# Diffusion layer: eight Euler steps against a polynomial in the adjacency, and the order of work in attention

### Which function is being tuned?

```python
def _L2_gnn_ref(x, adj_mx, alpha_train, w, d, fc_in_w, fc_in_b, vt):
    N_STEPS = 8
    x0 = jax.lax.stop_gradient(x)
    h = jnp.einsum('bnd,ed->bne', x, fc_in_w) + fc_in_b
    alph = jax.nn.sigmoid(alpha_train)[:, None]
    d_clamped = jnp.clip(d, 0.0, 1.0)
    w_eff = w * d_clamped @ w.T
    dt = jnp.float32(SPATIAL_SCALE / N_STEPS)

    def euler_step(h, _):
        ax = jnp.einsum('nm,bmd->bnd', adj_mx, h)
        f = alph * 0.5 * (ax - h) + h @ w_eff - h + x0
        return (h + dt * f, None)
    h, _ = jax.lax.scan(euler_step, h, None, length=N_STEPS)
    return h
...
x = x + _L2_gnn_ref(_layernorm(x, axis=-1), adj, ...)
```

### What was edited?

The eight steps are one linear map of the normalised input z, a polynomial of degree 8 in the scaled adjacency A with 128x128 coefficients. A set-up computes the square and the cube of A, the nine coefficients M and the part that comes from the bias. Per batch, z is multiplied by A and by its square (`spread`), the three are combined with M in groups of three (`mix`), and two products with the cube (`leap`) join the groups. Batches now run one by one, each with the front part of the next in between. The input product with `fc_in` is folded into M. Weights that only earlier layers need are put in a memory scope of their own, which ends before the diffusion, and are loaded later in the initial order. In attention two key and query products, an `attend`, the copy of the sums and half of the masks change places.

```diff
-                def step_high(j, q, s):
...
-                    pe.wait_ge(hF_low[q].sem, hF_low[q].done(j, s + 1))
-                    matmul_halves(pe, R[q][:, :], (W.high[:, :], W.low[:, :]),
-                                  (hF_parts[q].high[:, :], hF_parts[q].low[:, :]), True, False)
-                    pe.wait_ge(hT_high[q].sem, hT_high[q].done(j, s + 1))
                     for m in range(T):
-                        pe.matmul(R[q][:, :], hT_parts[q].high[:, m, :], A_t.high[:, m, :],
-                                  start=False, stop=False)
-                        pe.matmul(R[q][:, :], hT_parts[q].high[:, m, :], A_t.low[:, m, :],
-                                  start=False, stop=False)
...
-                    for s in range(STEPS):
-                        step_high(j, 0, s)
-                        turn(j, 1, s)
-                        step_low(j, 0, s)
-                        step_high(j, 1, s)
-                        turn(j, 0, s + 1)
-                        step_low(j, 1, s)
...
+                def spread(b, k):
+                    pe.wait_ge(zs_low.sem, zs_low.done(b))
                     for m in range(T):
+                        ins = matmul_halves(pe, (Z1, Z2)[k - 1][:, :], (zp.high[:, m, :], zp.low[:, m, :]),
+                                            (A[k - 1].high[:, m, :], A[k - 1].low[:, m, :]), m == 0, m == T - 1)
+                    ins.then_inc((z1_ready, z2_ready)[k - 1].sem, 1)
+                def mix(o, i, order, stop):
+                    for n, k in enumerate(order):
+                        at = i * BABY + k
+                        ins = matmul_halves(pe, o[:, :], (M.high[:, at, :], M.low[:, at, :]), zF[k],
+                                            n == 0, stop and n == BABY - 1)
+                    return ins
...
+                def mix_y(b):
...
+                    mix(YB, 2, (1, 0, 2), True).then_inc(y_ready.sem, 1)
+                def leap(o, high, low):
+                    pe.wait_ge(*high)
                     for m in range(T):
+                        for a in (A[2].high, A[2].low):
+                            pe.matmul(o[:, :], t_high[:, m, :], a[:, m, :], start=False, stop=False)
+                    pe.wait_ge(*low)
+                    for m in range(T):
+                        ins = pe.matmul(o[:, :], t_low[:, m, :], A[2].high[:, m, :], start=False, stop=(m == T - 1))
+                    return ins
+                def turn(o, src):
+                    for t in range(T):
+                        ins = pe.transpose(o[:, t * P:(t + 1) * P], src[:, t * P:(t + 1) * P], res["ident"][:, :])
+                    return ins
+                def power(k, mt):
+                    for l in range(T):
+                        cols = slice(mt * P, (mt + 1) * P)
+                        ins = matmul_halves(pe, bank[mt][:, :], (An_high[:, l, cols], An_low[:, l, cols]),
+                                            (A[k - 1].high[:, l, :], A[k - 1].low[:, l, :]), l == 0, l == T - 1)
+                    ins.then_inc(a_made[k], 1)
...
+                    pe.wait_ge(w_kept, 5)
+                    for o, w in ((bank[7][:, 0:D], WP[0]), (bank[5][:, :], W14), (bank[6][:, :], W58)):
+                        pe.matmul(o, res["fc_in_w"][:, :], w, start=True, stop=True).then_inc(q_made, 1)
+                    pe.wait_ge(l_set, 1)
+                    for i in range(BABY):
+                        for k in range(BABY):
+                            at = i * BABY + k
+                            ins = pe.matmul(bank[4][0:BABY, i * D:(i + 1) * D], L[:, at, :], WP[K - 1 - at],
+                                            start=(k == 0), stop=(k == BABY - 1))
+                    ins.then_inc(brow_made, 1)
+                    pe.wait_ge(an_low, 1)
+                    pe.wait_ge(a_low[0], T)
+                    for mt in range(T):
+                        power(1, mt)
+                    pe.wait_ge(brow_kept, 1)
+                    turn_z(0, 0)
+                    pe.wait_ge(m_done, 1)
+                    spread(0, 1)
+                    pe.wait_ge(a_low[1], T)
+                    for mt in range(T):
+                        power(2, mt)
+                def front(b, q):
+                    set_up()
+                    pe.wait_ge(sums_set, 3)
+                    for k in range(2):
+                        for m in range(T):
+                            for a in (A[k].high, A[k].low):
+                                ins = pe.matmul(OT[0:BABY, :], sums[:, k, :], a[:, m, :],
+                                                start=(k == 0 and m == 0 and a is A[k].high),
+                                                stop=(k == 1 and m == T - 1 and a is A[k].low))
+                    ins.then_inc(av_made, 1)
+                    spread(0, 2)
+                    pe.wait_ge(a_low[2], T)
+                    pe.wait_ge(av_one, 1)
+                    for o, i in ((YB, 2), (UB, 1), (OB, 0)):
+                        pe.matmul(o[:, :], brow[:, i, :], avF, start=True, stop=(i == 2)).then_inc(r_made, 1)
+                    pe.wait_ge(r_kept, 1)
+                    turn(TB, oF).then_inc(r_turned, 1)
+                    pe.wait_ge(m_low, 1)
+                    mix_y(0)
+                    leap(UB, (r_high, 1), (r_low, 1)).then_inc(r_made, 1)
+                    pe.wait_ge(r_kept, 2)
+                    turn(TB, oF).then_inc(r_turned, 1)
+                    mix(UB, 1, range(BABY), False)
+                    leap(OB, (r_high, 2), (r_low, 2)).then_inc(r_made, 1)
+                    pe.wait_ge(r_kept, 3)
+                def main(b, q, nxt):
+                    pe.wait_ge(y_copied.sem, y_copied.done(b))
+                    turn(TB, fm).then_inc(y_turned.sem, 1)
+                    mix(OB, 0, range(BABY), False)
+                    leap(UB, (y_high.sem, y_high.done(b)), (y_low.sem, y_low.done(b))).then_inc(u_ready.sem, 1)
+                    if nxt:
+                        spread(nxt[0], 1)
+                    pe.wait_ge(u_copied.sem, u_copied.done(b))
+                    turn(TB, fm).then_inc(u_turned.sem, 1)
+                    if nxt:
+                        turn_z(*nxt)
+                        spread(nxt[0], 2)
+                    leap(OB, (u_high.sem, u_high.done(b)), (u_low.sem, u_low.done(b))).then_inc(o_ready.sem, 1)
+                    if nxt:
+                        mix_y(nxt[0])
+                        mix(UB, 1, range(BABY), False)
+                    pe.wait_ge(o_copied.sem, o_copied.done(b))
+                    pe.wait_ge(x_done.sem, x_done.freed(b))
+                    turn(OT, oF).then_inc(o_turned.sem, 1)
...
+                def add_terms(n):
+                    for k in range(STEPS - n):
+                        ins = v.scalar_tensor_tensor(out=Mf[:, k, :], in0=WP[n], scalar=DT * comb(k + n, k),
+                                                     in1=Mf[:, k, :], op0=ALU.mult, op1=ALU.add)
+                    ins.then_inc(v_sum, 1)
+                    v.wait_ge(v_sum, n + 1)
...
                             project(*nxt, 4)
                         if b is not None and u + 1 < U:
                             scores(b, q, u + 1)
+                        if nxt and u == 2:
+                            if prev:
+                                pe.wait_ge(x1_ready.sem, x1_ready.done(prev[0]))
+                            project(*nxt, 2)
                         if b is not None:
                             turn(b, q, u, 0)
                             turn(b, q, u, 1)
...
                                 pe.wait_ge(rsumsF_ready.sem, rsumsF_ready.done(prev[0]))
                             project(*nxt, 1)
                         if nxt and u == 2:
-                            if prev:
-                                pe.wait_ge(x1_ready.sem, x1_ready.done(prev[0]))
-                            project(*nxt, 2)
+                            project(*nxt, 3)
                         if nxt and u == 3:
                             scores(*nxt, 0)
                         if u == 0 and prev:
                             attend(*prev, U - 1)
-                        elif u > 1 and b is not None:
+                        elif u and b is not None:
                             attend(b, q, u - 1)
                         if b is not None:
                             turn(b, q, u, 2)
                             turn(b, q, u, 3)
-                        if u == 1 and b is not None:
-                            attend(b, q, 0)
                         if nxt and u == 0:
                             project(*nxt, 0)
-                        if nxt and u == 2:
-                            project(*nxt, 3)
                 run(pe, front, main)
 
             @block.scalar
...
                         exp(b, q, u, 1)
                         if nxt and u == 0:
                             copy_h(*nxt)
+                        if prev and u == 1:
+                            copy_sums(prev[0])
                         if nxt and u == 3:
```

(180 more changed lines are left out.)

288 lines of the change are left out of this document (179 added, 109 removed).

### What does the profiler show before the change?

How to read it: one execution, slowest core, us unless ns; L and a number is a source line. 1 busy time by engine, 2 the same in 40 slices (tenths; PEclk the granted TensorE clock), 3 DMA queues, 4 the chain that set the end, 5 groups by cost and what they waited for, 6 DMA issues and landing times. The chain is left out here.

```text
span 4819.0 us, 85054 instructions
## 1 busy us (share of the span) xinstructions
PE 4408.9 (91%) x28835; PEld 3629.8 (75%) x28835; DVE 2517.6 (52%) x9231; ACT 2068.7 (43%) x6351; POOL 306.1 (6%) x508
## 2 busy tenths in 40 slices
PE   8899998788899999999999989999777789999999
PEld 5688875566677778999999957666444468888888
DVE  3355548777655554444444435554555555555555
ACT  1244434444333334555555516555555533333332
POOL 1000000111000000000000000000222100000000
PEclk9999999999899999999999959999899989999999
DMA  4000000000000000000000000000000000000000
GB/s 151 0 1 0 0 1 0 0 0 0 1 0 0 0 0 1 1 1 2 1 1 1 2 0 0 0 0 0 1 0 0 1 3 5 5 5 5 5 5 8
DMA packets 31666, 25.04 MB, mean 5 GB/s; under 512 B 4250, under 2 KB 28882, under 8 KB 30932
## 3 DMA queue, kind: packets, MB, share of 16 engines
q1 hardware_dynamic: 30052, 20.94, 1.4%
q10 hardware_dynamic: 1392, 1.38, 0.1%
HBM read 18.12 MB, written 4.19 MB: 5 GB/s over the span
## 5 line engine op out<-in xcount | busy, mean ns | idle before, releaser
L703 PEld LDWEIGHTS psum<-r_L_W,m_hF 128*128 128x128 f32 (+1 forms) x6144 | 763.1, 192 | 110.6 <-issue 46.5
L703 PE MATMUL psum<-r_L_W,m_hF 128*128 128x128 f32 (+1 forms) x6144 | 774.4, 276 | 12.3 <-ACT m_hF L764 12.3
L1484 PE MATMUL psum<-l_hz,r_W_hhT 128*128 128x16 f32 (+2 forms) x4096 | 584.0, 278 | 7.8 <-DVE l_hz L1699 7.7
L1484 PEld LDWEIGHTS psum<-l_hz,r_W_hhT 128*128 128x128 f32 x4096 | 524.5, 193 | 16.2 <-DVE l_hz L1699 12.8
L759 ACT ACTIVATE m_gate<-psum 128x512 f32<-128x512 f32 (+1 forms) x384 | 228.8, 596 | 620.5 <-PE psum L192 618.9
L862 DVE SCALAR_TENSOR_TENSOR m_acc<-psum,m_c,m_acc 128x128 f32<-128x128 f32 x1344 | 378.4, 344 | 177.3 <-PE psum L703 170.8
L192 PE MATMUL psum<-m_z_high,m_W_high 128*128 128x512 f32 (+1 forms) x1024 | 438.3, 428 | 29.9 <-DVE m_W_low L830 15.1
L808 DVE TENSOR_TENSOR m_hF<-psum,m_gate 128x512 f32<-128x512 f32 (+1 forms) x384 | 262.5, 689 | 388.4 <-ACT m_gate L759 385.1
L192 PE MATMUL psum<-m_z_high,m_W_low 128*128 128x512 f32 (+1 forms) x1024 | 406.0, 396 | 0.0
L192 PE MATMUL psum<-m_z_low,m_W_high 128*128 128x512 f32 (+1 forms) x1024 | 405.8, 396 | 0.0
L764 ACT ACTIVATE m_hF<-psum,r_L_b 128x512 f32<-128x512 f32 x384 | 252.5, 686 | 334.9 <-PE psum L192 214.4
(11 more groups left out here) (296 smaller groups left out, 7826.8 us busy)
## 6 DMA issues: line engine op xcount, KB each, us to landing
r_X<-in_x SPq DMA_DIRECT2D x16, 256.0 KB, 4.5
out_x<-r_X SPq DMA_DIRECT2D x16, 256.0 KB, 2.2
r_L_W<-in_L_w1T SPq DMA_DIRECT2D x1, 1364.0 KB
r_L_W<-in_L_w3T SPq DMA_DIRECT2D x1, 1364.0 KB
r_adj_t<-in_adj_t ACTq DMA_DIRECT2D x1, 1024.0 KB, 6.3
r_L_W<-in_L_w2T SPq DMA_DIRECT2D x8, 128.0 KB
r_WihT<-in_WihT SPq DMA_DIRECT2D x1, 1024.0 KB
r_WhhT<-in_WhhT SPq DMA_DIRECT2D x1, 1024.0 KB
```

What stands on the lines that cost most here:

```text
L703: ins = pe.matmul(Y[e % 2][:, t * P:(t + 1) * P], hF[e % 2 * C + j][0:size, t * P:(t + 1) * P], w["W2"][0:size, e, j, :], start=(j == 0), ...
L1484: return pe.matmul(gate(par, n, c0, c0 + wide), res["W_hhT"][:, ORDER[n] * D:(ORDER[n] + 1) * D], hz[:, t % 2, h0:h0 + wide], start=False, ...
```

### What were the times without the change?

| | before |
|---|---|
| median of 3 runs | 4820.26 us |
| profiled execution, its own time | 4820.78 us |
| its span in the profile | 4819.0 us |
| TensorE matmul (PE) busy | 4408.9 us (91%) |
| VectorE (DVE) busy | 2517.6 us (52%) |
| ScalarE (ACT) busy | 2068.7 us (43%) |
| PE busy from 1300 to 1700 us | 388.59 of 400 us |
| DVE busy from 1300 to 1700 us | 216.44 of 400 us |
| ACT busy from 1300 to 1700 us | 131.84 of 400 us |
| granted TensorE clock from 1300 to 1700 us | 1.00 |
| PE busy from 3600 to 4000 us | 306.89 of 400 us |

### What did the forecast say?

The prediction took TensorE to bound the diffusion: about 582 to 376 us, 206 less, minus 4 for stalls, gives 202 saved, with nothing for attention. It forecast 4618 us, range 4588 to 4652, chance of faster 0.97.

### Faster or slower?

The edit saved 5.6% of the run time.

The changed kernel takes 4551.48 us (median of 4 runs, 4549.47 to 4554.70) against 4821.59 us of the kernel before on the same chip: a ratio of 0.9441, 95% interval 0.9425 to 0.9458, or 270 us less. The prediction was 4618 us, 4588 to 4652.

What follows compares the result with a forecast made beforehand.

Steps and rivals of the forecast that it cites:

- TensorE stays the bound of the diffusion: Diffusion: VectorE and ScalarE lose work too and have time between interleaved pieces, so TensorE should stay the bound.
- 19.5 us per batch: Diffusion, main passes: 75 products at 0.237 us plus 4 x 0.35 us of transposes, 19.2 us, say 19.5 per batch.
- 70 us of set-up: Diffusion set-up, from the layer's end to the first main pass: 70 us, some products at the slower pace.
- The diffusion in sum: Whole diffusion stage: from about 582 to 376 us, 206 us less.
- the 4 us for stalls: Diffusion: 4 us taken off the 206 us saving for stalls, leaving 202 us.
- Nothing for attention, give or take 10 us: Attention: moving the projection only changes where TensorE's 34.8 us wait falls; saving nothing, give or take 10 us.

### Why was the prediction right in its direction and too high in its time?

The measured outcome has two causes. The main one is the diffusion: with it alone the kernel took 4597.44 against 4819.80 us, 222 us less, as TensorE bounds that stage and has fewer products per batch to do. The second is the order of work in attention: with it alone 4775.54 us, 44 us less. Together they make 266 of the 270 us that were measured. The diffusion alone would have landed inside the stated range of 4588 to 4652 us; the attention put the time below it.

- **TensorE stays the bound of the diffusion: right.** The prediction cut the 512-column products per batch from 120 to 75 and the transposes from 40 to 16, and held that VectorE and ScalarE would keep up. In the trace of after the batches follow each other every 18.82 us with TensorE idle for 0.9 us in all from 1334 to 1620 us.
- **19.5 us per batch: a little high.** The term was 75 products at 0.237 us, 1.4 us of transposes and some slack, 306 us for 16 batches. The products came every 0.227 us; from the first main pass to the last transposes it is 294 us (1334.2 to 1627.7), 12 us less than the sum. The pitch came from rows of before: eleven products in 2.55 us, which is 0.232 each and not the 0.234 that the prediction gave, and four slower ones.
- **70 us of set-up: right, in part by luck.** Products that were counted made 37 us of it; the other 33 were an estimate without rows, so that the sum came out within 1 us is partly luck. It took 70.7 us from the end of the layer before to the first main pass, with 0.42 us per product for a while after a wait of 2.83 us, at a granted clock of 0.50 (1294.2 to 1299.5); in the main passes it is 0.227 at 1.00. The Trainium skill, "TensorE: Matmul & The Clock Gate", section "What's actually happening", names two states of the array's clock, 1.2 and 2.4 GHz. The granted clocks of 0.50 and 1.00 agree with that, and the starts 0.42 and 0.227 us apart nearly.
- **The diffusion in sum:** 206 us less were forecast before the 4 us for stalls, the trace shows 215.3 (579.5 to 364.2).
- **Nothing for attention, give or take 10 us: this step failed.** The prediction read one idle row, 34.8 us ahead of a key projection, and held that the move only changes where that wait falls. In the trace of after that wait is still most of what it was (30.3 against 39.5 us over the stage), and yet the stage is 50 us shorter. With the second key projection alone put back it is 30.3 us again, the same as in the full change, and the kernel is 23 us slower. So that wait was not the thing to price. What sets the pace is a chain per batch: the tail of the batch before frees the projection bank, then come the first key projection, its rotation, the second projection, its rotation, and behind it the rotated keys that the next score products wait for. From the start of the score tile to the end of that chain it is 7.3 us in a batch of after; with VectorE's tail and TensorE's two key projections back at their old places it is 10.4 us, and the kernel takes 4595.65 us, 44 more than the 4551.48 of the full change. Only 14 of the 16 batches have the whole chain, and on average over them it is 7.59 and 10.76 us: 14 x 3.17 = 44. Both moves are needed: with the tail alone put behind all four masks it is 4585.53 us, with the second projection alone put to the end of the tile 4574.70. The time that the chain lost shows in the rows at its end: score products waiting for the rotated keys 20.8 us before and 3.4 after, the value projection behind the second rotation 11.8 and 0.0.
- **Part of that is TensorE's clock.** With the tail alone put back TensorE waits 3.63 instead of 2.17 us ahead of the projection, the next projection lasts 1.92 instead of 1.12 us, and the granted clock there is 0.50 instead of 1.00, in the whole stage 0.93 against 0.97. The move of the tail by 1.47 us would be 21 us over the 14 batches; 34 were measured. TensorE's busy time over the masked tiles, for the same instructions, grew from 302.9 to 317.8 us.
- **The other idle row of TensorE was worth little.** The copy of the sums, moved ahead, took away 21 us of waiting; with it put back, the kernel was 8 us slower (4559.71). Of the 21 us taken away, 17.5 came back as idle time ahead of two other TensorE rows.

A product that waits holds the products behind it: with the tail late, TensorE sits idle for 3.63 us ahead of the projection, and the six transposes that follow it in the program start only behind it, at 3407.93. The Trainium skill, "PSUM — Partial Sum Buffer", section "Engine vs sequencer instructions", says that matmuls start and complete in program order; this trace agrees.

The range missed because it held only the spread of the diffusion's terms. The 10 us given to attention had no row behind them, and the attention part of the change touches a chain that runs 14 times: 1 us on it is 14 us.

### What carries over to other kernels?

Price a reordering by the chain that it shortens, not by the idle row at the instruction that moves: take one iteration's timeline, find the bank or buffer that is handed on, write down the time from its release to the end of its last use before and after the move, and multiply by the number of iterations that have the whole chain. Look also at the rows that wait for the chain's end. The idle row at the moved instruction can stay the same while the iteration changes (30.3 us with the second key projection early and late, and 23 us between them), or vanish for little (21 us for 8). Where an engine is saturated, as in this diffusion, counting its instructions at the pitch of the rows forecast the stage to within 12 us (376 forecast, 364 measured).

### What did the runs show of the hardware beyond that?

- The same kind of 512-column product with a weight load each starts every 0.234 us in the old diffusion (1837.41 to 1839.28, eight products) and every 0.227 in the new one. The old one has the faster pace too, in the three products with the 128x128 weight just ahead (1836.73 to 1837.41, 0.227 each). What sets the difference was not tried.
- The same wait of 2.17 us ahead of the first key projection was followed by different paces: six transposes behind it last 0.82 us in the changed kernel and 1.45 us with the second key projection put back. The granted clock was 1.00 in the first (3391.2 to 3394.5) and 0.51 in the second (3400.5 to 3402.0). So the length of that wait alone does not decide the pace; what else does, the runs do not say.
